# First sweep of a six-sweep graph kernel: most tiles as a rounded part and a remainder, row sums of joint tiles by a column of ones, held tiles of four rows read late

**Trace summary.** The page is one execution under the profiler, slowest core; times in us unless marked ns, Lnnn a source line. Parts: engine busy times, 40 slices in busy tenths (PEclk is TensorE's granted clock), DMA queues, the critical chain, the costliest instruction groups (busy, mean ns, idle before and its releaser), DMA issues.

```text
span 1339.5 us, 17278 instructions
## 1 busy us (share of the span) xinstructions
PE 1285.0 (96%) x5911; PEld 792.2 (59%) x5911; DVE 930.6 (69%) x1207; ACT 715.7 (53%) x880; POOL 267.5 (20%) x175
## 2 busy tenths in 40 slices
PE   8999999999999899999999999998899999999987
PEld 3544444433232233778787788886677767767764
DVE  6666665551010365999999989896888788788885
ACT  1111111011110123688787877776788788788795
POOL 0111110010000010011111100005234334354345
PEclk9999999998999999999999999999999999999999
DMA  9886665555999899899999999970000000000000
GB/s 367 314 316 251 251 219 204 173 188 181 382 333 400 309 352 407 307 353 374 351 371 359 376 356 361 382 291 0 1 0 1 1 1 1 1 18 14 1 1 32
DMA packets 81087, 288.01 MB, mean 215 GB/s; under 512 B 9466, under 2 KB 11130, under 8 KB 81018
## 3 DMA queue, kind: packets, MB, share of 16 engines
q1 hardware_dynamic: 78768, 286.30, 57.2%
q10 hardware_dynamic: 2250, 0.82, 0.2%
HBM read 284.98 MB, written 2.10 MB: 214 GB/s over the span
## 4 chain that ended last, share of the span: by engine, by line
PE 79%; DVE 8%; ACT 4%; issue 4%; DMA 3%; POOL 1%; POOLq 0%; ACTq 0%; DVEq 0%; SPq 0%
PE acc L1298 17%; PE acc L1536 7%; PE acc L1454 7%; PE acc L1388 7%; PE acc L1449 6%; PE acc L1450 6%; DMA raw<-in_adj_s 3%; DVE t_lo L1029 2%; PE rs L1306 2%; PE acc L1526 2%; PE acc L1527 2%; PE acc L1530 2%; PE e L1491 2%; PE e L1493 2%; PE rs L1491 2%
## 5 line engine op out<-in xcount | busy, mean ns | idle before, releaser
L1029 DVE TENSOR_TENSOR t_lo<-raw,t_hi 128x1024 fp32r<-128x1024 f32 x256 | 311.1, 1259 | 26.7 <-ACT t_hi L743 21.8
L743 ACT ACTIVATE t_hi<-raw 128x1024 fp32r<-128x1024 f32 x256 | 261.5, 1054 | 40.5 <-PE acc L1454 39.9
L1449 PE MATMUL acc<-t_hi,st_hi 128*128 128x512 f32 x512 | 201.9, 394 | 0.9 <-ACT t_hi L743 0.9
L1450 PE MATMUL acc<-t_hi,st_lo 128*128 128x512 f32 x512 | 199.5, 390 | 0.0
L613 POOL TENSOR_TENSOR ring_lo<-ring,p_hi 128x1024 fp32r<-128x1024 f32 x64 | 155.4, 2429 | 220.0 <-ACT p_hi L799 219.9
L1298 PE MATMUL acc<-raw,x 128*128 128x512 f32 x400 | 179.3, 597 | 0.0
L1454 PE MATMUL acc<-t_lo,st_hi 128*128 128x512 f32 x512 | 159.5, 393 | 5.8 <-DVE t_lo L1029 5.0
L1103 DVE TENSOR_TENSOR ring<-ring,e 128x1024 f32<-128x1024 f32 x128 | 154.0, 1212 | 0.1
L793 ACT ACTIVATE ring<-ring 128x1024 f32<-128x1024 f32 x128 | 134.2, 1054 | 25.0 <-DVE ring L1103 24.9
L1298 PEld LDWEIGHTS acc<-raw,x 128*128 128x128 f32 x400 | 73.7, 190 | 92.0 <-issue 92.0
L1536 PE MATMUL acc<-ring,x 128*128 128x512 f32 x256 | 120.2, 592 | 0.0
(11 more groups left out here) (220 smaller groups left out, 1878.8 us busy)
## 6 DMA issues: line engine op xcount, KB each, us to landing
raw<-in_adj_s SPq DMA_DIRECT2D x506, 512.0 KB, 5.7
kept_t<-in_adj_s SPq DMA_DIRECT2D x8, 512.0 KB, 6.6
x<-in_x SPq DMA_DIRECT2D x4, 512.0 KB, 10.3
kept_x<-in_adj_s SPq DMA_DIRECT2D x4, 512.0 KB, 6.4
kept_e<-in_adj_s SPq DMA_DIRECT2D x4, 512.0 KB, 7.7
kept_l<-in_adj_s SPq DMA_DIRECT2D x4, 512.0 KB, 6.5
kept_s<-in_adj_s SPq DMA_DIRECT2D x4, 512.0 KB, 6.7
kept_v<-in_adj_s SPq DMA_DIRECT2D x4, 512.0 KB, 6.9
```

Of the source, the lines that this page charges most:

```text
L743: nc.scalar.activation(t_hi[:, g % HL, :], raw[:, k, :], ACT.Copy).then_inc(hi_done, 1)
L1029: nc.vector.tensor_tensor(t_lo[:, k, :], raw[:, slot_no(s, c, g), :], t_hi[:, k, :].bitcast(F32), ALU.subtract).then_inc(lo_done, 1)
L1449: mm(a[:, :], block_of(st_h, b), hi[:, m], start=(g == 0 and j == 0), stop=False)
L1450: mm(a[:, :], block_of(st_l, b), hi[:, m], start=False, stop=False)
```

**Old kernel.**

| what | value |
|---|---|
| time, median of 3 runs | 1339.89 us (1339.15 to 1343.9) |
| profiled execution, its own time | 1341.3 us |
| its span | 1339.5 us |
| PE / DVE / ACT / POOL busy | 1285.0 / 930.6 / 715.7 / 267.5 us |
| HBM read | 284.98 MB |
| line L867 (row sums of sweep 0), mean of one | 1269 ns |
| line L1029 (remainders, sweeps 4 and 5), mean of one | 1259 ns |
| line L743 (rounded parts, sweeps 4 and 5), mean of one | 1054 ns |

**Computes.**

```python
x = _layernorm(x + (1/(sum(adj,1)+beta))[:,None] * (adj @ x + beta[:,None]*x) @ K + bias)      # layer 0
h = relu(adj @ (x @ W1) + b1); h = relu(adj @ (h @ W2) + b2); h = relu(adj @ (h @ W3) + b3)     # layer 1, 20 wide
x = _layernorm(x + relu(h + x))
x = _layernorm(x + (adj * d[:,None] * d[None,:]) @ (x @ W + b))     # layer 2, d = 1/(sqrt(sum(adj,1)) + 1e-8)
x = _layernorm(x + adj @ x + gamma * softmax((x @ Wl) @ (x @ Wr).T) @ x @ Wh @ Wg)              # layer 3
```

**Change tried.** In sweep 0 all joint tiles and `PLAIN_SPLIT` of the others in each row (86 of 128 tiles) are multiplied as a rounded part (`t0_hi`, by ScalarE) and a remainder (`t_lo`, by VectorE) against `x_hi` and `x_lo`, six float32r products in place of two float32 ones; the other 42 stay float32, now against `x` itself (the copy `x0` is gone). Within a row the joint fields are mixed in among the others. `h_a` gets a 21st column of ones, so the joint product also yields the row sums of the joint tiles; VectorE adds up only the tiles that are not joint (64 additions for 120), and `epilogue_1` adds both with four more small products. The held tiles of rows 0 to 3 are streamed through the ring in sweep 0 and read again into their places at its end (16 tiles; before, the 4 of row 1), as `t0_hi`, `t_lo`, `x_hi` and `x_lo` lie in their space. What TensorE does early in sweep 1 (`fill`) is now fields 4, 5 of row 4 and 5 of row 5, before fields 0, 1 of row 0 and 2, 3 of row 2. Cut to its core:

```diff
 H = 20
+HA = H + 1
...
-LATE = 1
-FILL = {0: (0, 1), 2: (2, 3)}
+LATE = (0, 1, 2, 3)
+FILL = {4: (4, 5), 5: (5,)}
...
     mine = [d for d in range(NC) if used(s, c, d) and not (s == 1 and d in FILL.get(c, ()))]
+    if s == 0 and c == 0:
+        return mine
     if s == 0:
-        last = [d for d in mine if c > 0 and d in KEPT[c] and d != c - 1] + [d for d in mine if d == c - 1]
+        joint, plain = list(range(c)), [d for d in mine if d > c + 1] + [d for d in (c, c + 1) if d < NC]
+        mine = []
+        while joint or plain:
+            due = len(mine) * c >= (c - len(joint) + 1) * NC - NC // 2
+            mine.append(joint.pop(0) if joint and (due or not plain) else plain.pop(0))
+        last = [c - 1]
     else:
         last = [d for d in (c + 1, c - 1, c) if d in mine and d in KEPT[c]]
         if s == 1:
...
-        mine = {1: [6, 7, 5], 2: [1, 0, 3, 2]}[s]
+        mine = {1: [6, 7], 2: [1, 0, 3, 2]}[s]
...
+PLAIN = [[n for n, i in enumerate(ITEMS[0, c]) if not i.fused] for c in range(NC)]
+PLAIN_SPLIT = (0, 4, 5, 5, 5, 5, 4, 2)
+
+
+def split_tiles(c):
+
+    n, k = len(PLAIN[c]), PLAIN_SPLIT[c]
+    return [m for m in range(NG) if m not in PLAIN[c]] + [PLAIN[c][(2 * j + 1) * n // (2 * k)] for j in range(k)]
+
+
+SPLIT_0 = [sorted(split_tiles(c)) for c in range(NC)]
...
+        o_s_rest = sb("o_s_rest", [P, NB * HA - CW])
         with ExitStack() as narrow:
             kept_x = sb("kept_x", [P, 4, TW], F32, narrow)
+        with ExitStack() as early:
+            t0_hi = sb("t0_hi", [P, HL, TW], F32R, early)
...
+                x_hi = sb("x_hi", [P, NB * D], F32R, early)
             st5_hi = sb("st5_hi", [P, NB * D], F32R, swp)
             with ExitStack() as early:
-                x0 = sb("x0", [P, NB * D], F32, early)
+                x_lo = sb("x_lo", [P, NB * D], F32R, early)
...
+        row_folded = sums[:, 0, :]
+        row_picker = comb[:, H:HA]
...
-            for r in range(NC):
-                for n, i in enumerate(ITEMS[0, r]):
+            for c in range(NC):
+                for n, i in enumerate(ITEMS[0, c]):
                     if i.seq == t:
-                        sp.wait_ge(sum_done, r * NSUM + max(n, 1))
-            sp.wait_ge(pe_tile, t + 1)
+                        if i.fused:
+                            sp.wait_ge(pe_tile, JOINT_AT[c, n])
+                            return
+                        if (c, n) in SPLIT_LIST:
+                            sp.wait_ge(lo_done, split_no_0(c, n) + 1)
+                        else:
+                            sp.wait_ge(pe_tile, SPLIT_AT[c, n])
+                        sp.wait_ge(sum_done, sums_through(c, n))
+                        return
+            sp.wait_ge(pe_tile, ring_through(t))
...
             def load_late():
                 sp.wait_ge(pe_acc, NC)
-                for d in KEPT[LATE]:
-                    for h in range(2):
-                        sp.dma_start(kept_tile(LATE, d, h), tile(LATE, 2 * d + h)).then_inc(late_in, 16)
+                for c in reversed(LATE):
+                    for d in KEPT[c]:
+                        for h in range(2):
+                            sp.dma_start(kept_tile(c, d, h), tile(c, 2 * d + h)).then_inc(late_in[c], 16)
...
+            def operand_hi(part):
+                act.wait_ge(x_in[part], 16)
+                nc.scalar.activation(cols(x_hi, part, NB * D // XP), cols(x, part, NB * D // XP),
+                                     ACT.Copy).then_inc(x_hi_done, 1)
+
+            def first_row(c):
+                for n, i in enumerate(ITEMS[0, c]):
+                    if c == 0 and n % (NG // XP) == 0:
+                        operand_hi(n * XP // NG)
+                    if n in SPLIT_0[c]:
+                        u = split_no_0(c, n)
+                        wait_tile(act, 0, c, i)
+                        if u >= HL:
+                            act.wait_ge(pe_tile, SPLIT_AT[SPLIT_LIST[u - HL]])
+                        nc.scalar.activation(t0_hi[:, u % HL, :], tile_of(0, c, i), ACT.Copy).then_inc(hi_done, 1)
+                    if c == 0:
+                        if n == 4:
+                            for dst, src in consts:
+                                nc.scalar.dma_start(dst[:, :], src).then_inc(const_in, 16)
+                        continue
+                    if n == 2:
+                        evacuate(0, c - 1, 1 - c % 2)
+                        store_ahead(0, c - 1)
+                    if n == 4:
+                        second(0, c - 1)
+                    if n == 8:
+                        deviation(0, c - 1)
+                    if n == 10:
+                        normalise(0, c - 1)
+                    if n == 12:
+                        transposed(0, c - 1)
+                if c > 0:
+                    next_h(0, c - 1)
+
             def flat(s, r):
-                if s == 0 and r == 0:
-                    return
                 ps, pr = before(s, r)
                 evacuate(ps, pr, pr % 2)
                 if ps < 3:
...
+            nc.vector.memset(h_a[:, :], 1.0).then_inc(memset_done, 1)
...
-                dve.wait_ge(sum_done, c * NSUM + NSUM)
-                nc.vector.tensor_tensor(rsum[:, 0:CW], rsum[:, 0:CW], rsum[:, CW:2 * CW],
+                dve.wait_ge(sum_done, sums_through(c, PLAIN[c][-1]))
+                if c > 0:
+                    dve.wait_ge(S["mm1"], done("mm1", 0, c) - 1)
+                nc.vector.tensor_tensor(row_folded, rsum[:, 0:CW], rsum[:, CW:2 * CW],
                                         ALU.add).then_inc(S["rr"], 1)
+
+            def operand_lo(part):
+                dve.wait_ge(x_hi_done, part + 1)
+                nc.vector.tensor_tensor(cols(x_lo, part, NB * D // XP), cols(x, part, NB * D // XP),
+                                        cols(x_hi, part, NB * D // XP).bitcast(F32), ALU.subtract).then_inc(x_lo_done, 1)
+
+            def remainder(c, n):
+                u = split_no_0(c, n)
+                dve.wait_ge(hi_done, u + 1)
+                nc.vector.tensor_tensor(t_lo[:, u % HL, :], tile_of(0, c, ITEMS[0, c][n]),
+                                        t0_hi[:, u % HL, :].bitcast(F32), ALU.subtract).then_inc(lo_done, 1)
+
+            def first_row(c):
+                for n in range(NG):
+                    if c == 0 and n % (NG // XP) == 0:
+                        operand_lo(n * XP // NG)
+                    if n in SPLIT_0[c]:
+                        remainder(c, n)
+                    if n in PLAIN[c][1:]:
+                        row_sum(c, PLAIN[c].index(n))
+                    if n == PLAIN[c][-1]:
+                        fold(c)
+                    if c > 0:
+                        if n == 4:
+                            residual_1(0, c - 1)
+                        if n == 5:
+                            residual_2(0, c - 1)
+                        if n == 6:
+                            statistics(0, c - 1)
+                        if n == 8:
+                            scales(0, c - 1)
...
-                    dve.wait_ge(fill_mm, 1)
-                    nc.vector.tensor_copy(sums[:, 0, :], ahead[0]).then_inc(fill_done, 1)
-                    dve.wait_ge(fill_mm, 2)
-                    dve.wait_ge(sums_done, stored(0, 2))
-                    nc.vector.tensor_tensor(sums[:, 2, :], acc[0], sums[:, 2, :], ALU.add).then_inc(fill_done, 1)
+                    for n, c in enumerate(sorted(FILL)):
+                        dve.wait_ge(fill_mm, n + 1)
+                        dve.wait_ge(sums_done, stored(0, c))
+                        nc.vector.tensor_tensor(sums[:, c, :], (ahead[0], acc[0])[n], sums[:, c, :],
+                                                ALU.add).then_inc(fill_done, 1)
...
+                    if stored(0, c):
+                        pe.wait_ge(sums_done, stored(0, c))
                     for b in range(CB):
-                        i = mm(e1[:, b:b + 1], block_of(rsum, b), ones_f[:, 0:1], start=True, stop=True)
+                        i = mm(e1[:, b:b + 1], block_of(row_folded, b), ones_f[:, 0:1], start=True,
+                               stop=not stored(0, c))
+                        if stored(0, c):
+                            i = mm(e1[:, b:b + 1], block_of(sums[:, c, :], b), row_picker, start=False, stop=True)
...
-                    t = tile_of(0, c, i)
-                    for j in range(GB):
-                        m = mm(a[:, :], block_of(x0, i.d * CB + i.h * GB + j), t[:, j * CW:(j + 1) * CW],
-                               start=(n == 0 and j == 0), stop=False)
+                    blocks_of = [(i.d * CB + i.h * GB + j, slice(j * CW, (j + 1) * CW)) for j in range(GB)]
+                    if n in SPLIT_0[c]:
+                        u = split_no_0(c, n)
+                        hi, lo = t0_hi[:, u % HL, :], t_lo[:, u % HL, :]
+                        if u == 0:
+                            pe.wait_ge(x_lo_done, XP)
+                        pe.wait_ge(hi_done, u + 1)
+                        for b, m in blocks_of:
```

(180 more changed lines are left out.)

17 lines of the change are left out of this document (6 added, 11 removed).

**Outcome.** New time over old: 0.9847, so faster.

The changed kernel takes 1319.6 us (median of 4 runs, 1318.16 to 1323.62), the kernel before 1340.1 us: a ratio of 0.9847, 95% interval 0.9822 to 0.9872, 20.5 us or 1.5% less. The forecast was 1318 us within 1308 to 1330 us.

What follows compares the result with a forecast made beforehand. The prediction took TensorE to bound the first sweep, with all later sweeps starting earlier by what is left: 1339.9 - 34 + 6 + 4 + 2 = about 1318 us, 8 times in 10 between 1308 and 1330 us.

Steps and rivals of the forecast that it cites:

- TensorE bounds the first sweep: First sweep, ending near 291 us: TensorE is the limit, busy throughout, with VectorE busy for about two thirds of the time.
- 34 us less for 86 tiles, 0.40 us each: First sweep: moving 86 of 128 tiles to rounded part and remainder takes 86 x 0.40 = 34 us off TensorE.
- The 1.36 us of a two-part tile: Price taken from the sixth sweep: a tile handled as rounded part and remainder takes 1.36 us to the next tile.
- The 1.76 us of a float32 tile: Price taken from the first sweep: two plain float32 tiles take 3.52 us, 1.76 us each.
- 6 to 7 us more for the products that add the joint row sums: First sweep: seven added groups of small products with the stored sums, 0.95 us each, cost 6 to 7 us.
- 4 us for waits of TensorE on VectorE, from square roots queued on ScalarE: First sweep: VectorE, waiting for square roots queued behind roundings, now and then makes TensorE wait for a remainder; 4 us in all.
- 2 us for twelve more late tiles and for less filling work: After the first sweep: 1 us for twelve more held tiles read then, and 1 us for the smaller filling work.
- The way to a slower kernel: VectorE without slack: VectorE loses its lead, TensorE waits 3 to 4 us in most rows, late tiles hold the ring 10 us: about 1348 us.

**Why the prediction was right in its sum, and where its terms were not.**

The main cause of the measured 20.5 us is TensorE's time in the first sweep, where it was busy without a break in the middle rows (34.00 of the 34 us from 100 to 134 us before): 86 of 128 tiles went from two float32 products to six float32r ones. With the two-part tiles alone taken back and all the rest of the change kept (the joint tiles then being multiplied by the rounded `x` alone), the kernel took 1346.65 us, 27 us more than the changed kernel. Point by point:

- **TensorE bounds the first sweep.** Right. With 28 tiles fewer in two parts, VectorE has 28 operations of 1.3 us less to do and the kernel still took 10.0 us longer. In the traces a large product (512 columns) in float32 starts about 0.87 us after the one before, one in float32r 0.23 us. The Trainium skill's page FP8 and Floating Point Precision, section TensorE Precision Notes, says that a true float32 product makes four passes through the array. The traces agree: 0.87 is 3.8 times 0.23.
- **34 us less for 86 tiles, 0.40 us each.** Mechanism right, size too high: 28 us, 0.32 to 0.33 us each. In the times it is the 27 us by which the kernel with no tile in two parts is slower, and 1.2 us that the changed kernel loses to a wait in its last row (below). The rows of the traces give the same: rows 1 to 6, with 70 of the tiles, took 217.98 us with none in two parts and 195.39 us in the changed kernel, and the last row, with 16, took 40.61 us with none in two parts and 35.38 us with the wait removed, 27.8 us together. (28 tiles alone measured 10.0 us in the times, 0.36 us each, and 8.4 us in the trace, 0.30 us each.) The 1.36 us of a two-part tile came from the sixth sweep, where such tiles follow each other. In the first sweep small products stand in between: those that finish the row before, and a joint product behind every second joint tile. The first large product behind small ones is followed 0.32 us later by the next, and a joint product starts 0.32 us behind the last large one, both instead of 0.23. The timeline of the changed kernel shows it for the two tiles of a joint field, with small products before and behind:

```profile
136.22 0.28 PE L1353 MATMUL e<-ones_f,sums 128*128 128x1 f32 x2
...
137.93 0.48 PE L1452 MATMUL acc<-t_hi,x_hi 128*128 128x512 f32 x1
138.25 0.39 PE L1453 MATMUL acc<-t_hi,x_lo 128*128 128x512 f32 x1
...
138.93 0.62 PE L1456 MATMUL acc<-t_lo,x_hi 128*128 128x512 f32 x2
139.38 0.39 PE L1452 MATMUL acc<-t_hi,x_hi 128*128 128x512 f32 x1
139.60 0.39 PE L1453 MATMUL acc<-t_hi,x_lo 128*128 128x512 f32 x1
...
140.28 0.61 PE L1456 MATMUL acc<-t_lo,x_hi 128*128 128x512 f32 x2
140.83 1.06 PE L1469 MATMUL rs<-raw,h_a 128*21 128x512 f32 x8
```

  From 137.93 to 140.83 us it is 2.90 us, 1.45 us a tile. The same two tiles of a joint field took 3.52 us in float32, so a joint tile gains 0.31 us. The 1.76 us of a float32 tile held for these alone, as a small product stands behind them too. Six other float32 tiles in a row took 1.735 us each in the kernel before:

```profile
115.04 10.57 PE L1298 MATMUL acc<-raw,x 128*128 128x512 f32 x24
125.45 0.60 PE L1245 MATMUL e<-ident,xn 128*128 128x128 f32 x4
```

- **6 to 7 us more for the products that add the joint row sums.** Right. With no tile in two parts, what remains of the change cost 6 us by the ratio to the kernel before (1.0044). The group of row-sum products takes 1.71 us from its start to the next large product (136.22 to 137.93 us above) where it took 0.81 us (256.80 to 257.61 us before): 0.90 us, seven times, 6.3 us.
- **4 us for waits of TensorE on VectorE, from square roots queued on ScalarE.** Wrong cause, and too high wherever the clock does not fall. In rows 1 to 6 the trace has no wait of a product for a remainder. The one wait is in the last row, where VectorE's fold of the row sums stands second, waits 7.93 us for TensorE's products of the row before and gives its lead away. It costs 1.2 us, and 4.0 us with the fall of the clock that came with it in the profiled execution. With the fold moved behind the tenth tile the row took 35.38 us in place of 39.34, at a granted clock of 1.00, and two kernels that kept the early fold and the full clock took 36.57 us for it.
- **2 us for twelve more late tiles and for less filling work.** The reads were hidden, as forecast: with twelve of the sixteen left out the kernel took 1320.1 us against 1319.6, though runs 8 us apart cannot tell nothing from the 1 us that was charged. The ring went on 21.9 us behind the end of the sweep with all sixteen and 23.0 us without the twelve; before it was 21.0 us. The 0.9 us more than before is as long as the seventh group of added row-sum products, which lies there (1.78 us to the next product against 0.88 us before). The filling work, one field less, was not measured by itself.
- **The way to a slower kernel: VectorE without slack.** It did not come about, but it is near: the forecast had VectorE busy for 30.5 us of a middle row, and the trace has it busy for 31.85 of the 33 us of row 4 and for 26.59 of the 32 us of row 3. With 14 more tiles in two parts TensorE waited 8.3 us for remainders and the kernel was 3.9 us slower than without them (1322.66 against 1318.8 us, both with the late fold).

Together: -28 (two parts) + 6 (row sums and the rest) + 1.2 (last row) = -20.8 us, against -20.5 measured. The 28 and the 6 us come in part from the same kernel with no tile in two parts, so it is the rows of the traces (27.8 us) and the groups (6.3 us) that check them. The forecast had -34 + 6 + 4 + 2 = -22. The sum was close by luck: a gain set 6 us too high stood against charges set about 5 us too high.

**What to carry to other kernels.**

Where TensorE is the limit and VectorE and ScalarE have slack, a float32 product against a rounded part and a remainder pays until VectorE's work per row reaches TensorE's; here 86 of 128 tiles was within it and 100 was past it. Take the price of a tile from a stretch with the same neighbours: with small products in between, the two-part tile of a joint field was 0.09 us dearer than in the stretch from which its price was taken, a quarter of the expected gain. In an in-order queue, look for the operation whose wait belongs to the row before and see how early it falls in the shortest row; if nothing needs its result, move it back.

**What was not expected of the hardware.**

A wait of under 1 us can come with a loss of three times its length. In the last row of the first sweep of the changed kernel's profiled execution TensorE ran products of one column for 1.7 us (236.14 to 237.85 us), then four large ones, and waited 0.94 us for a remainder until 239.97 us. Its granted clock was 0.50, the 1.2 GHz level, from about 239 to about 246 us, and the row took 39.34 us. Behind the same wait in two other kernels (28 tiles fewer in two parts; twelve tiles fewer read late) it stayed at 1.00 and the row took 36.57 us. What decides between the two is not shown. The Trainium skill's page TensorE: Matmul & The Clock Gate, section What's actually happening, calls the slow state the default which activity lifts. The fall in the profiled execution agrees with it, as TensorE had little to do there; the two kernels whose clock stayed up do not bear it out at this place.

Times of one kernel differ with the mean granted clock. The changed kernel's runs took 1318.16, 1318.77, 1320.43 and 1323.62 us at 0.993, 0.992, 0.991 and 0.988; the kernel that differs by the fold alone, moved behind the tenth tile of the last row, took 1314.88 and 1316.74 us at 0.993 and 1320.51 us at 0.990. So a gain of 1 to 4 us in a row is seen in the trace and not in a median of five.
